# Softmax row maxima read from two PSUM banks by one instruction in a fused two-layer transformer

## The diff under test

Two matmuls fill both banks of N, and one VectorE instruction reads both and writes two columns of `mx`. The stage mx is there 18 times per image instead of 36, and `attend(k)` has one before and one after the clamp. TensorE now starts a pair with `begin`, which waits until the last block in N has been taken.

```diff
 def attend(k):
-    m = 4 * (k - 1)
-    return (f"a0.{k} " + (f"pv.{k - 2} " if k > 1 else "") + f"mx.{m} mx.{m + 1} cl.{k - 1} mx.{m + 2} mx.{m + 3} "
+    m = 2 * (k - 1)
+    return (f"a0.{k} " + (f"pv.{k - 2} " if k > 1 else "") + f"mx.{m} cl.{k - 1} mx.{m + 1} "
             + (f"og.{(k - 5) // 4} " if k in (5, 9) else ""))
...
-            def begin_bank(self, x, stage):
-
-                i = self.stages.index(stage)
-                last = [s_ for s_ in self.stages[:i] if x in areas(s_)][-1]
-                self.begin(x, stage, lag=int(last.split(".")[0] == stage.split(".")[0]))
...
# VectorE
                     elif name == "mx":
                         t.await_full("N", stage)
-                        v.tensor_reduce(mx[:, k:k + 1], N[0:TC, k % 2, 0:T], AX.X, ALU.max)\
+                        v.tensor_reduce(mx[:, 2 * k:2 * k + 2], N[0:TC, :, 0:T], AX.X, ALU.max)\
                             .then_inc(taken["N"], 1)
...
# TensorE
-                        t.begin_bank("N", stage)
-
-                        hh, c = divmod(k, NC_)
-                        mm(N[0:TC, k % 2, 0:T], q1s[0:SROWS, hh, c * TC:(c + 1) * TC], k1s[0:SROWS, hh, :],
-                           start=True, stop=True).then_inc(full["N"], 1)
+                        t.begin("N", stage)
+                        for i in range(2):
+                            hh, c = divmod(2 * k + i, NC_)
+                            last = mm(N[0:TC, i, 0:T], q1s[0:SROWS, hh, c * TC:(c + 1) * TC], k1s[0:SROWS, hh, :],
+                                      start=True, stop=True)
+                        last.then_inc(full["N"], 1)
```

## The program it belongs to

```python
    def _L1_attn_ref(x, qkv_w, qkv_b, qkv_B, proj_w, proj_b, proj_B):
        ...
        q, k, v = (qkv[0], qkv[1], qkv[2])
        attn = jnp.einsum('bhnd,bhmd->bhnm', q, k) * scale
        attn = jax.nn.softmax(attn, axis=-1)
        out = jnp.einsum('bhnm,bhmd->bhnd', attn, v)
```

## The kernel as it stood

| | before |
|---|---|
| time, median of 3 | 5946.82 us |
| lowest, highest | 5889.75, 6025.47 us |
| the profiled execution's own time | 5908.42 us |
| its span in the trace | 5906.7 us |
| mean granted TensorE clock | 0.806 of full speed |
| TensorE matmul busy | 5201.8 us, 88% |
| VectorE busy | 2836.2 us, 48% |
| ScalarE busy | 1551.9 us, 26% |
| row maxima on VectorE (L921) | 1152 of 433 ns, 455.5 us |
| matmuls for them (L1232) | 1152 of 419 ns, 404.8 us |
| chain that ended last | PE 75%, DVE 9%, SPq 5%, issue 5% |

### Its profile

The page is one execution under the profiler, slowest core; times in us unless marked ns, Lnnn a source line. Parts: engine busy times, 40 slices in busy tenths (PEclk is TensorE's granted clock), DMA queues, the critical chain, the costliest instruction groups (busy, mean ns, idle before and its releaser), DMA issues.

```text
span 5906.7 us, 81633 instructions
## 1 busy us (share of the span) xinstructions
PE 5201.8 (88%) x27936; PEld 3827.4 (65%) x27936; DVE 2836.2 (48%) x7409; ACT 1551.9 (26%) x2528; POOL 410.3 (7%) x547
## 2 busy tenths in 40 slices
PE   3788988888989898988899899898999998889988
PEld 2566666666666666666666666666666666666665
DVE  3444455454455444454544454544544445454443
ACT  1222222222222222222222222222222222222221
POOL 1000000000000000000000000000000000000000
PEclk8678878788878788787888787887778878888878
DMA  3111011111011111011111011110111101111000
GB/s 90 28 22 29 20 28 28 18 24 29 20 29 28 18 24 29 19 27 18 30 24 28 21 27 18 24 29 19 28 18 24 29 19 27 18 30 24 12 3 12
DMA packets 99142, 147.53 MB, mean 25 GB/s; under 512 B 25527, under 2 KB 87762, under 8 KB 98706
## 3 DMA queue, kind: packets, MB, share of 16 engines
q1 hardware_dynamic: 98706, 141.67, 11.6%
HBM read 86.92 MB, written 7.31 MB: 16 GB/s over the span
## 4 chain that ended last, share of the span: by engine, by line
PE 75%; DVE 9%; SPq 5%; issue 5%; DMA 3%; ACT 3%; POOL 1%; POOLq 0%; ACTq 0%; DVEq 0%
PE area_a L1019 12%; PE area_b L1019 10%; PE area_m L1027 7%; PE area_n L1027 6%; PE area_n L1232 5%; SPq L450 4%; PE area_b L1037 3%; PE area_a L1037 3%; PE area_n L1044 3%; DMA k0s<-scratch 3%; PE area_n L1045 2%; DVE mx L921 2%; PE area_m L1182 2%; PE area_m L1044 2%; PE area_m L1045 2%
## 5 line engine op out<-in xcount | busy, mean ns | idle before, releaser
L921 DVE TENSOR_REDUCE mx<-area_n 91x1 f32<-91x273 f32 x1152 | 455.5, 433 | 347.2 <-PE area_n L1232 346.7
L1019 PE MATMUL area_b<-xT,w_gu 96*128 96x273 f32 x1536 | 547.0, 515 | 0.0
L1232 PE MATMUL area_n<-k1s,q1s 96*91 96x273 bf16 x1152 | 404.8, 419 | 109.0 <-DVE mx L921 100.7
L1019 PE MATMUL area_a<-xT,w_gu 96*128 96x273 f32 x1536 | 488.4, 471 | 0.0
L1019 PEld LDWEIGHTS area_b<-xT,w_gu 96*128 96x128 f32 x1536 | 376.5, 253 | 116.1 <-issue 16.3
L1027 PE MATMUL area_n<-w_dn,hid 128*91 128x192 f32 x2304 | 399.3, 328 | 38.0 <-DVE hid L973 30.2
L540 POOL TENSOR_SCALAR rstd<-mv 91x3 f32<-91x3 f32 x192 | 44.1, 230 | 5425.6 <-DVE mv L728 5425.6
L1019 PEld LDWEIGHTS area_a<-xT,w_gu 96*128 96x128 f32 x1536 | 347.4, 231 | 89.5 <-issue 3.7
L1027 PEld LDWEIGHTS area_n<-w_dn,hid 128*91 128x91 f32 x2304 | 358.4, 159 | 64.3 <-issue 53.5
L1232 PEld LDWEIGHTS area_n<-k1s,q1s 96*91 96x91 bf16 x1152 | 146.6, 152 | 337.8 <-DVE mx L921 282.8
L1044 PE MATMUL area_n<-pT_both,v 96*32 96x273 f32 x768 | 271.3, 438 | 58.4 <-ACT pT_both L655 58.3
(11 more groups left out here) (246 smaller groups left out, 9370.5 us busy)
## 6 DMA issues: line engine op xcount, KB each, us to landing
img<-in_x SPq DMA_DIRECT2D x96, 784.0 KB, 5.2
q1s<-scratch SPq DMA_DIRECT2D x192, 102.4 KB, 3.4
k1s<-scratch SPq DMA_DIRECT2D x192, 102.4 KB, 4.4
out<-outb SPq DMA_DIRECT2D x32, 204.8 KB
q0s<-scratch SPq DMA_DIRECT2D x32, 102.4 KB, 5.1
k0s<-scratch SPq DMA_DIRECT2D x32, 102.4 KB, 5.1
h<-in_txt SPq DMA_DIRECT2D x32, 57.8 KB
w<-in_L_ffn_W SPq DMA_DIRECT2D x2, 576.0 KB
```

Source lines behind the costliest of these rows:

```text
L921: v.tensor_reduce(mx[:, k:k + 1], N[0:TC, k % 2, 0:T], AX.X, ALU.max)\
L1019: last = mm(area[x][0:rows_, j, 0:n], w(j, kc), rhs[:, kc, 0:n], start=(kc == 0), stop=(kc == NK - 1))
L1232: mm(N[0:TC, k % 2, 0:T], q1s[0:SROWS, hh, c * TC:(c + 1) * TC], k1s[0:SROWS, hh, :], start=True, stop=True).then_inc(full["N"], 1)
```

## Timing with the edit

Run time went up by 3.7%.

The kernel takes 6162.21 us, the median of 10 runs (6145.38 to 6197.51), against 5960.69 us for the kernel before (10 runs, 5889.75 to 6025.47). The ratio is 1.0371, 95% interval 1.033 to 1.0411: slower by 3.7%. (Ratios here leave out executions more than 1.5% above the fastest of the same kernel, so one can differ a little from the ratio of two medians.)

The account below looks back on a forecast made before the run. TensorE, taking its stages in program order, was held to pace the kernel. To 5940 us, 82 us for 31 images, some 8 for the last and a little for the clock were added: 6045 us, range 5990 to 6130.

Parts of the forecast that it names:

- The second pair waits for both banks: Between a head's score and value matmuls: waiting for both banks adds 0.37 us per head at half clock, 0.14 at full.
- The sum without the clock: Over the whole kernel: 2.6 us longer per image, 82 us for 31 images, some 8 us for the last.
- VectorE's saved time is off the path: At each head's maxima: VectorE's saving, 2 x 0.43 against 0.73 us, does not shorten TensorE's path.
- A little more is to be expected from the clock: a sparser TensorE may fall to 1.2 GHz one or two heads sooner.: In the heads' maxima: the clock drops to half one or two heads sooner, at 0.9 us each.

## Looking back

### Why the prediction was wrong

The prediction was 6045 us (5990 to 6130), measured were 6162. The main cause is that the second pair of maxima's matmuls must now wait, on TensorE's own path, until VectorE has read both banks. With the score matmuls moved into this wait, and the two-bank instruction kept, the kernel took 5956 us. The prediction had this wait. What failed is the clock.

Two terms are used below. "Equal clock": an execution's time at 1.2 GHz follows from its mean granted clock and its span, and a line through 25 executions of the kernel before, 0.388 us per us at 1.2 GHz, gives the time that a kernel without the change would take at the same clock. Of an image, the "maxima stretch" goes from the first maximum's matmul to the transpose of the maxima; the "rest" is all its other work, which the change does not touch.

- **The second pair waits for both banks.** Forecast: it starts 1.53 us after the first at half clock instead of 0.99, and the scores at 1.97 instead of 1.60 (its own terms, 1.53 + 0.46, add up to 1.99). Measured: 1.50 and 1.99; heads 3.61 us apart instead of 3.22. At full clock 0.14 us a head was forecast; heads went from 2.26 us (2545.27 to 2547.53, matmul to matmul) to 2.50, 0.24 more. Part of the difference is a wait that the forecast lacked: at full clock the next head's first pair also waits, 0.18 us, for the last maximum.
- **The sum without the clock.** Forecast: 82 us for 31 images and 8 for the last. The last image's stretch grew by 8.9 us. With the measured 0.24 and 0.39 us, and the forecast's three heads at full and six at half clock, the sum is 104 us (an estimate), 14 more than forecast. Of it 81 us are spent at 1.2 GHz, so at equal clock 104 - 0.388 x 81 = 72 us should show, and over all executions the kernel stands 73 us above the one before. With the score matmuls in the wait this +73 became -18 us: it is the exposed wait, not the two-bank read, that costs. Two single-bank reads with a pair's wait cost 44 us.
- **VectorE's saved time is off the path.** It saved 39 us of work, and nothing came of it. Right.
- **"A little more is to be expected from the clock: a sparser TensorE may fall to 1.2 GHz one or two heads sooner."** This is the step that failed: about 8 us of it had gone into the sum, and I looked for it only inside the maxima. Measured: the kernel after spends 273 us more at 1.2 GHz, worth 106 us at 0.388, than those 25 executions, and about 343 us, worth 133, more than the ten taken beside it. Less the 81 us that the waits themselves spend there, the clock cost 74 to 102 us (an estimate). It was not lost where the forecast looked: of the eight distances between an image's heads 1.7 were wholly at full clock before and 1.2 after, half a head sooner. In the two traces over half of the difference (140 of 263 us) lies in the rests: the 31 grew from 4722 to 4862 us, because 20 of them lasted 159 us or more instead of 4. The same instructions take 149.5 us at a mean clock of 0.87, or 160.7 at 0.80. (The trace before spans 5907 us, 54 less than that kernel's median, so a typical one would differ by less.)
- **Why the clock was lost.** Not by sparseness alone, as far as the runs tell. With the maxima untouched and 1.9 us of dense work added to every image, the kernel before took 6113 us, beside 6002 without: 51 us of the added time at equal clock, 74 by the clock. One matmul more per image put 110 us between two forms of the kernel after, 19 of them at equal clock. So an image's length alone, with no new idle time, costs this kernel 1.2 to 1.5% through the clock. With a pair's wait two thirds as long the kernel before lost no clock at all. Activity counts too: with the waits of the kernel after filled by unread matmuls, and as long as before, the clock rose to 0.808 and the time fell to 6019 us; 9 of its 31 maxima stretches then held full clock throughout. That 7 of 31 maxima stretches of the kernel before had at most 15.2 us at half clock, and after the change none less than 23.3, does not tell the two apart: with dense work added and the maxima untouched none had less than 26. Which share of the clock's cost is placement among its steps and which sparseness stays open.

The Trainium skill, "TensorE: Matmul & The Clock Gate", Part 1, says that the throttled state is the default, that activity releases it, and that the monitor's time runs freely and does not start anew with a kernel. The traces agree: with the waits filled 9 of 31 maxima stretches held 2.4 GHz throughout, and in the kernel before the same maxima spent from 11.4 to 29.1 us at 1.2 GHz, image by image. The section "Terms" of that page puts the penalty at half of the throttled time when every second clock pulse is passed; by that rule 273 us would cost 137 us, an estimate. Here the kernel before's executions gave 0.388 per us: less in the maxima stretches (0.26 to 0.28), where TensorE also waits for VectorE, than in the rests (0.43 to 0.46).

### What to carry to other kernels

Merging two hand-overs into one halves the instructions but makes the producer wait for the last byte of both buffers; where a double buffer hid the reader, put other work of the producer between the two fills before merging (here that turned +3.7% into -0.8%, or 18 us less than before at equal clock). Where TensorE's clock switches within a loop turn, take two sums: the one at equal clock, and the time at the lower level, read over the whole turn and not only where the change acts. A difference of one or two per cent in such a kernel may be placement; compare kernels at equal clock before crediting or blaming the edit.

### What the runs showed of the hardware

- A reduction of 273 PSUM columns takes 433 ns and one of 2 x 273, over two banks, 723: the second bank's columns add 290 ns, 1.06 ns a column, and 143 ns less than an instruction of their own.
- The kernel before, unchanged, took from 5919 to 6047 us in 25 executions, and its mean granted clock accounts for that spread with a scatter of 4.3 us. An image's rest comes in a few lengths, most often about 149.5, 152.5, 155.5 and 160.6 us, with about 40, 46.5, 52 and 64.5 us at 1.2 GHz.
- Time at 1.2 GHz costs 0.26 (before) and 0.28 us per us (after) in the maxima stretch, which VectorE's reads share, and 0.46 and 0.43 in the rest (lines fitted over images 3 to 30 of the two traces).
- A single matmul of 480 columns put between two dense groups held TensorE for 0.29 us at full clock, from its start to that of the next matmul; a second one right behind it took 0.20 us.
